# A six-group opening, with GpSimd rounding half of Wk and ScalarE issuing Wk's first two eighths

## The chip, the cores and the metric

The kernel runs on all 8 cores of one Trainium2 chip, each on its own two of the 16 sequences. The metric is the time of the slowest core in microseconds. Three runs of the kernel before gave 1645.03, 1645.33 and 1647.15 us, a median of 1645.33 us.

## The reference

x is 16 x 4096 x 1024 in float32 in the setup; as the program is built, a core takes S = 2 sequences of T tokens and processes NGG groups of 128 tokens (64 here, since each per-group instruction appears 64 times in the profile). Per sequence:

```python
xn = layernorm(x)
q, k, v = xn @ wq.T, xn @ wk.T, xn @ wv.T           # 16 heads of 64
qf, kf = elu(q) + 1, elu(k) + 1
attn = (qf @ (kf^T v)) / (qf . sum(kf) + 1e-6)       # linear attention
out = x + attn @ wo.T + bo
out += sigmoid(xr @ W_r.T) * (relu(xk @ W_k.T)**2 @ W_v.T)   # xr, xk mix xn with its predecessor
```

## The kernel before

The work has two phases. Phase 1 goes once over the 64 groups. It normalises each group of 128 tokens, turns it, computes K features and sums kf^T xn over the tokens. Phase 2 goes over tiles of 512 tokens with the other six weights. The change touches only the opening of phase 1 and the bounds of its chunks.

In phase 1 a group gg passes through these steps. SyncE loads 512 KB of tokens (`load_x`, L837) into one of four buffers. VectorE takes the statistics (`sums`, L420, two BATCH_NORM_STATS2; `moments`, L427), ScalarE computes the reciprocal deviation (`rstd`, L663 and L666), VectorE writes the normalised bf16 tokens (`apply`, L433). TensorE turns them (`x_transposes`, L190, 8 transposes), ScalarE copies them from PSUM to XF (`x_evacuate`, L675). TensorE multiplies XF by each half of Wk, 8 matmuls of 128x512 (`k_half`, L199). ScalarE computes the negative part and its exponential (`k_exp`, L686 and L689), VectorE adds the positive part (`k_feature`, L442), giving `kf_tm`.

When all groups of a chunk have features, TensorE computes 16 blocks of kf^T xn for the chunk (`m_block`, L226, one matmul per group of the chunk), and VectorE adds each into MT (`m_add`, L459 or L462). The blocks of a chunk are spread behind the K halves of the next chunk (`blocks_behind`). `CH` on L45 gives the chunks. A block needs the bank that `m_add` of the block two before it has read.

Wk comes in float32, in eight eighths of 512 KB: four for each half of its output columns, two rows of 512 columns each. SyncE issues all eight (`load_w`, L852) behind the first four token loads. Each eighth is rounded to bf16 by `w_cast` on two engines, one row on ScalarE (L656, semaphore `ac_wc`) and one on VectorE (L414, `dv_wc`). Chunk 0 is done eighth by eighth (`k_piece`, L214: two matmuls for one eighth and one group) for all four groups together, since four PSUM banks hold its sums. A semaphore waits on each rounded eighth. Until work is there, TensorE multiplies zeros (`zeros`, L258).

Each engine runs its instructions in the written order. A VectorE instruction that waits on a token load therefore holds everything written behind it. SyncE likewise: `load_x(gg)` for gg of 4 and more waits until group gg-4 has been applied, and what is issued behind it waits too.

GpSimd is free in the opening after its memsets (`gp_init`). From the first finished group on it sums kf_tm over groups (L807, L810) and issues small transfers of later weights.

Of the kernel before, what the change touches and what calls it, by code (L numbers as in the profile page):

```python
# [8 lines left out]
AF = mybir.ActivationFunctionType  # L9
# [16 lines left out]
    "dv_pad", "dv_mr", "dv_mk", "dv_p",  # L26
    "dv_qmin", "dv_qf", "dv_eps", "dv_rc", "dv_rec", "dv_qn", "dv_u", "dv_w", "dv_y",

    "ac_wc", "ac_ln", "ac_rstd", "ac_xt", "ac_krl", "ac_kexp",
    "ac_ar", "ac_ak", "ac_qexp", "ac_rl", "ac_ka", "ac_p", "ac_th",  # L30

    "gp_init", "gp_ks", "gp_ksb", "gp_xb",
]


def build(S, T):
# [5 lines left out]
    NGG = NTILES * GPT  # L42


    CH = ((0, 4), (4, 8), (12, 8), (20, 8), (28, 4), (32, 8), (40, 8), (48, 8), (56, 8))  # L45
    CHUNK = [n for n, (g0, size) in enumerate(CH) for _ in range(size)]
    FIRST = (0, 5)
    LAST = (4, 8)
    G0 = CH[0][1]
# [105 lines left out]
    def job(gg, h):  # L155

        return G0 * h + gg if gg < G0 else 2 * gg + h

    def k_bank(n):

        return (0, 1, 2, 7)[n % 4] if n < 2 * G0 else n % 3

    def k_bank_user(n):

        return n - 4 if n < 2 * G0 else 4 + n % 3 if n < 2 * G0 + 3 else n - 3

    def xslot(gg):
        return (gg + 4) % 20
# [14 lines left out]
    def tensor(pe):  # L183
# [9 lines left out]
        def k_half(gg, h):  # L193
            n, q = job(gg, h), gg // GPT % 2
            ts = slice(16 + gg % GPT * 128, 144 + gg % GPT * 128)
            pe.wait_ge(sem["ac_xt"], gg + 1)
            pe.wait_ge(sem["dv_kf"], k_bank_user(n) + 1)
            for c in range(NCH):
                m = pe.matmul(PS[k_bank(n)][:, :], XF[q][:, c, ts], WT["wk"][:, c, HS[h]],  # L199
                              start=(c == 0), stop=(c == NCH - 1))  # L200
            m.then_inc(sem["pe_k"], 1)

        def k_piece(p, gg):

            h, n = p // 4, job(gg, p // 4)
            ts = slice(16 + gg * 128, 144 + gg * 128)
            pe.wait_ge(sem["ac_wc"], p + 1)
            pe.wait_ge(sem["dv_wc"], p + 1)
            if p == 0:
                pe.wait_ge(sem["ac_xt"], gg + 1)  # L210
            if p == 4:
                pe.wait_ge(sem["dv_kf"], k_bank_user(n) + 1)
            for c in (2 * (p % 4), 2 * (p % 4) + 1):
                m = pe.matmul(PS[k_bank(n)][:, :], XF[0][:, c, ts], WT["wk"][:, c, HS[h]],  # L214
                              start=(c == 0), stop=(c == NCH - 1))
            if p % 4 == 3:
                m.then_inc(sem["pe_k"], 1)

        def m_block(n, b):
# [37 lines left out]
            for i in range(count):  # L257
                pe.matmul(PS[5][:, :], kvT[0][:, 0:128], kvT[0][:, 0:512], start=True, stop=True)  # L258

        zeros(24)  # L260
        pe.wait_ge(sem["d_id"], 16)
        x_transposes(0)
        zeros(6)
        x_transposes(1)
        zeros(2)
        for p in range(2):
            for gg in range(2):
                k_piece(p, gg)
        for gg in range(2, G0):
            x_transposes(gg)  # L270
        for gg in range(2, G0):
            for p in range(2):
                k_piece(p, gg)
        for p in range(2, 8):
            for gg in range(G0):
                k_piece(p, gg)
        m_blocks(0, 0, 2)
        x_transposes(G0)
        m_blocks(0, 2, 4)
        for gg in range(G0, NGG):  # L280
            for h in range(2):
                k_half(gg, h)
# [127 lines left out]
    def vector(dve):  # L410
# [34 lines left out]
        def m_add(n, b):  # L445
            mb, h, j = 16 * n + b, b // 8, b % 8
            dve.wait_ge(sem["pe_m"], mb + 1)
            if n in LAST:
                dve.wait_ge(sem["dv_m"], mb - 15)
                if n == LAST[0]:  # L450
                    dve.wait_ge(sem["ac_wc"], 8)
                else:
                    dve.wait_ge(sem["pe_kvt"], 3)
                dve.tensor_tensor(MTb[:, j, HS[h]], PS[4 + mb % 2][:, :], MT[:, j, HS[h]],
                                  ALU.add).then_inc(sem["dv_m"], 1)
            elif n in FIRST:
                if n > 0:
                    dve.wait_ge(sem["dv_m"], mb - 15)
                dve.tensor_copy(MT[:, j, HS[h]], PS[4 + mb % 2][:, :]).then_inc(sem["dv_m"], 1)  # L459
            else:  # L460
                dve.wait_ge(sem["dv_m"], mb - 15)
                dve.tensor_tensor(MT[:, j, HS[h]], PS[4 + mb % 2][:, :], MT[:, j, HS[h]],  # L462
                                  ALU.add).then_inc(sem["dv_m"], 1)
# [51 lines left out]
        sums(1)  # L515
        moments(1)
        apply(0)
        sums(2)
        moments(2)
        apply(1)  # L520
        sums(3)
        w_cast(0)
        moments(3)
        apply(2)
        w_cast(1)
        apply(3)
        w_cast(2)
        w_cast(3)
        k_feature(0, 0)
        w_cast(4)  # L530
        k_feature(1, 0)
        w_cast(5)
        k_feature(2, 0)
        w_cast(6)
        k_feature(3, 0)
        w_cast(7)
        sums(4)
        moments(4)
        apply(4)
        k_feature(0, 1)  # L540
        sums(5)
        k_feature(1, 1)
        moments(5)
        m_add(0, 0)
        k_feature(2, 1)
        apply(5)
        m_add(0, 1)
        k_feature(3, 1)
        sums(6)
        m_add(0, 2)  # L550
        moments(6)
        m_add(0, 3)
        dve.wait_ge(sem["d_mu"], 16)
        dve.tensor_scalar(omu, mu, -1.0, 1.0, ALU.mult, ALU.add)
# [95 lines left out]


    def scalar(act):
        def w_cast(i):
            act.wait_ge(sem["d_w%d" % i], 16)
            c = 2 * (i % 4)
            act.activation(WT["wk"][:, c, HS[i // 4]],  # L656
                           wst[i // 4][:, c, :], AF.Identity).then_inc(sem["ac_wc"], 1)

        def rstd(gg):
            act.wait_ge(sem["dv_mv"], gg + 1)  # L660
            if gg >= 4:
# [30 lines left out]
        def products(tj, c, pr, pk):  # L692
            if c == 0:
# [4 lines left out]
            act.activation(pk, XF[tj % 2][:, c, 16:528], AF.Identity,  # L698
                           scale=mu[:, NCH + c:NCH + c + 1]).then_inc(sem["ac_ak"], 1)

        act.wait_ge(sem["gp_init"], 1)

        act.activation(eT[0][:, 0:1], epsln, AF.Square)
        rstd(0)
        rstd(1)
        x_evacuate(0)
        rstd(2)
        x_evacuate(1)
        w_cast(0)
        rstd(3)  # L710
        w_cast(1)
        x_evacuate(2)
        w_cast(2)
        x_evacuate(3)
        w_cast(3)
        k_exp(0, 0)
        w_cast(4)
        k_exp(1, 0)
        w_cast(5)
        k_exp(2, 0)  # L720
        w_cast(6)
        k_exp(3, 0)
        w_cast(7)
        rstd(4)
        k_exp(0, 1)
        k_exp(1, 1)
        rstd(5)
        k_exp(2, 1)
        x_evacuate(4)
        k_exp(3, 1)  # L730
        for gg in range(G0, NGG):
            if gg + 2 < NGG:
                rstd(gg + 2)
            k_exp(gg, 0)
            if gg + 1 < NGG:
                x_evacuate(gg + 1)
            k_exp(gg, 1)
# [54 lines left out]
    def gpsimd(gp):  # L792
        gp.memset(kvT[0], 0.0)
        gp.memset(epsln, 1e-5)
        gp.memset(ones, 1.0)
        gp.memset(kvT[1], 0.0)
        for s in range(S):
            m = gp.memset(km[s], 0.0)
        m.then_inc(sem["gp_init"], 1)

        for gg in range(NGG):
            s, g = gg // NG, gg % NG
            gp.wait_ge(sem["dv_kf"], job(gg, 1) + 1)
            if g == 0:
                if s > 0:
                    gp.wait_ge(sem["gp_ksb"], s)
                gp.tensor_copy(ks, kf_tm[gg % 16]).then_inc(sem["gp_ks"], 1)  # L807
            else:
                gp.wait_ge(sem["gp_ks"], gg)
                gp.tensor_tensor(ks, ks, kf_tm[gg % 16], ALU.add).then_inc(sem["gp_ks"], 1)  # L810
            if g == NG - 1:
                gp.wait_ge(sem["gp_ks"], gg + 1)
                if s > 0:
                    gp.wait_ge(sem["pe_kvt"], 3 * s)
                gp.tensor_copy(ksb, ks).then_inc(sem["gp_ksb"], 1)
            if gg == 4:
                gp.wait_ge(sem["ac_wc"], 8)
                gp.wait_ge(sem["dv_wc"], 8)
            if 4 <= gg < 12:
                gp.dma_start(WT["wv"][:, gg - 4, :], w_h["wv"][:, gg - 4, :]).then_inc(sem["d_wv"], 16)  # L820
            if 12 <= gg < 52:
                nm, c = P2W[(gg - 12) // 8], (gg - 12) % 8
                gp.dma_start(wb_h[nm][:, c * C:(c + 1) * C], w_h[nm][:, c, :]).then_inc(sem["d_ws"], 16)
        gp.wait_ge(sem["d_bo"], 16)

        gp.wait_ge(sem["pe_q"], 2)
        for ga in range(NGG):
            gp.wait_ge(sem["d_r%d" % (ga % 3)], 16 * (ga // 3 + 1))
            gp.tensor_tensor(xb[ga % 3], xb[ga % 3], bo_bc, ALU.add).then_inc(sem["gp_xb"], 1)  # L829


    def sync(sp):
# [23 lines left out]
            sp.dma_start(WT[nm].rearrange("p c n -> p (c n)"),  # L856
                         wb_h[nm]).then_inc(sem["d_" + nm], 16)

        for gg in range(4):
            load_x(gg)  # L860
        for i in range(8):
            load_w(i)
        sp.dma_start(mu, mu_h).then_inc(sem["d_mu"], 16)
        for gg in range(NGG):
            if gg + 4 < NGG:
                load_x(gg + 4)
            if gg == NGG - 4:
# [127 lines left out]
```

## Time and profile before

| | before |
|---|---|
| median of 3 runs | 1645.33 us |
| profiled execution, device time | 1646.21 us |
| its span, slowest core (core 4) | 1644.7 us |
| spans of the eight cores | 1638.1 to 1644.7 us |
| granted TensorE clock, mean, by core | 0.994 (core 4) to 0.997 |
| TensorE busy | 1619.3 us (98%) |
| VectorE, ScalarE, GpSimd busy | 1113.2, 734.0, 323.9 us |
| DMA | 183.05 MB, mean 111 GB/s |

All rows are of core 4 unless they say otherwise. Times count from the span's start. In a timeline row the first number is the start, the second the duration of the merged group, and the brackets hold the idle time ahead of it with what ended it. Matmuls overlap, so the time from one matmul to the next is shorter than the duration of one.

### The profile page before, as it was taken

How to read it: one execution, taken by the hardware profiler on the slowest of the kernel's cores; microseconds unless marked ns; L12 is line 12 of the kernel's file. 1: busy time of each engine (PE TensorE's matmuls, PEld its weight loads, DVE VectorE, ACT ScalarE, POOL GpSimd, SP SyncE). 2: the span in 40 equal slices, each digit the busy share in tenths (PEclk: the TensorE clock that was granted, in tenths of full speed). 3: DMA queues.
4: the chain of work that ended last, by engine and by line, in shares of the span. 5: the costliest groups of instructions: out<-in, count | busy, mean ns of one | idle time of the engine just before them, and what ended most of it. 6: DMA issues, size and time to landing. Idle time of an engine off the chain costs nothing.

```text
span 1644.7 us, 25879 instructions; the slowest of 8 cores (1638.1 to 1644.7 us)
## 1 busy us (share of the span) xinstructions
PE 1619.3 (98%) x8016; PEld 745.5 (45%) x8016; DVE 1113.2 (68%) x1631; ACT 734.0 (45%) x1251; POOL 323.9 (20%) x188
## 2 busy tenths in 40 slices
PE   7999999999999999999999999999999999999998
PEld 3444444544444444444444444444444444444443
DVE  4766657666657667686676867767686776867654
ACT  4665545555544443434434343453434434343440
POOL 0443323333220202011111101102011111111101
PEclk9999999999999999999999999999999999999999
DMA  7586656865345332333223322332332233322321
GB/s 244 121 183 135 148 121 140 161 140 125 116 167 193 93 103 82 94 104 93 84 91 91 116 74 85 105 94 77 81 117 72 90 105 92 110 74 91 93 81 64
DMA packets 90133, 183.05 MB, mean 111 GB/s; under 512 B 6160, under 2 KB 57360, under 8 KB 89360
## 3 DMA queue, kind: packets, MB, share of 16 engines
q1 hardware_dynamic: 83088, 168.82, 34.2%
q0 software_dynamic: 6912, 12.59, 6.0%
q8 instruction: 68, 1.11, 0.3%
q14 instruction: 65, 0.53, 0.1%
HBM read 141.53 MB, written 62.91 MB: 124 GB/s over the span
## 4 chain that ended last, share of the span: by engine, by line
PE 94%; DVE 2%; DMA 2%; issue 1%; ACT 1%; SPq 0%; DVEq 0%; ACTq 0%
PE B L306 13%; PE B L226 13%; PE B L392 13%; PE B L378 13%; PE B L362 13%; PE B L199 13%; PE B L323 12%; PE B L190 2%; DMA ae<-rec 1%; PE B L214 1%; DVE B L619 1%; DVE qm L590 1%; PE B L334 1%; PE B L250 0%; PE B L347 0%
## 5 line engine op out<-in xcount | busy, mean ns | idle before, releaser
L829 POOL TENSOR_TENSOR xb<-xb,bo_bc 128x1024 f32<-128x1024 f32 x64 | 160.5, 2508 | 976.1 <-DMA xb<-x 926.0
L226 PE MATMUL B<-kf_tm,xn_tm 128*128 128x512 bf16 x1024 | 241.7, 380 | 4.0 <-DVE MT L459 4.0
L378 PE MATMUL B<-WT_wvf,k_act 128*128 128x512 bf16 x1024 | 239.3, 379 | 0.0
L362 PE MATMUL B<-WT_wr,xr 128*128 128x512 bf16 x1024 | 239.3, 379 | 0.0
L199 PE MATMUL B<-WT_wk,XF 128*128 128x512 bf16 x960 | 228.5, 381 | 1.0 <-ACT XF L675 1.0
L323 PE MATMUL B<-xk,WT_wkf 128*128 128x512 bf16 x1024 | 227.4, 379 | 0.0
L782 ACT ACTIVATE th<-B 128x512 f32<-128x512 f32 x128 | 76.1, 595 | 333.5 <-PE B L362 232.8
L306 PE MATMUL B<-XF,WT_wq 128*128 128x512 bf16 x1024 | 224.1, 379 | 0.0
L442 DVE SCALAR_TENSOR_TENSOR kf_tm<-B,ae 128x512 bf16<-128x512 f32 x128 | 88.5, 691 | 166.4 <-PE B L226 117.1
L810 POOL TENSOR_TENSOR ks<-ks,kf_tm 128x1024 f32<-128x1024 f32 x62 | 132.5, 2137 | 277.9 <-DVE kf_tm L442 277.7
L753 ACT ACTIVATE ae<-ae 128x512 f32<-128x512 f32 x128 | 80.1, 630 | 197.2 <-DVE ae L602 197.2
L226 PEld LDWEIGHTS B<-kf_tm,xn_tm 128*128 128x128 bf16 x1024 | 100.3, 98 | 126.0 <-issue 6.7
L362 PEld LDWEIGHTS B<-WT_wr,xr 128*128 128x128 bf16 x1024 | 100.2, 98 | 120.9 <-issue 0.2
L378 PEld LDWEIGHTS B<-WT_wvf,k_act 128*128 128x128 bf16 x1024 | 100.2, 98 | 120.8
L323 PEld LDWEIGHTS B<-xk,WT_wkf 128*128 128x128 bf16 x1024 | 99.0, 98 | 123.4 <-issue 5.9
L306 PEld LDWEIGHTS B<-XF,WT_wq 128*128 128x128 bf16 x1024 | 100.0, 98 | 120.1
L636 DVE SCALAR_TENSOR_TENSOR th<-th,B 128x512 f32<-128x512 f32 x128 | 87.6, 685 | 96.5 <-PE B L378 96.1
L590 DVE TENSOR_TENSOR qm<-qm,ae 128x512 bf16<-128x512 bf16 x128 | 52.2, 470 | 136.4 <-DMA ae<-rec 136.4
L686 ACT ACTIVATE ae<-B 128x512 f32<-128x512 f32 x128 | 76.3, 596 | 149.2 <-PE B L199 142.2
L199 PEld LDWEIGHTS B<-WT_wk,XF 128*128 128x128 bf16 x960 | 91.7, 98 | 101.9 <-issue 4.2
L648 DVE TENSOR_TENSOR xb<-th,xb 128x512 f32<-128x512 f32 x128 | 123.3, 963 | 13.4
L696 ACT ACTIVATE ae<-XF,mu_sb 128x512 f32<-128x512 bf16 x128 | 91.3, 714 | 77.4 <-DVE qm L590 64.0
(73 smaller groups left out, 1801.7 us busy)
## 6 DMA issues: line engine op xcount, KB each, us to landing
x_tm<-x SPq DMA_DIRECT2D x64, 512.0 KB, 6.1
xb<-x SPq DMA_DIRECT2D x64, 512.0 KB, 3.6
y<-xb SPq DMA_DIRECT2D x63, 512.0 KB, 2.7
xnt<-XF SPq DMA_DIRECT2D x16, 1024.0 KB, 8.9
ae<-rec SPq DMA_DIRECT2D x64, 256.0 KB, 5.4
XF<-xnt SPq DMA_DIRECT2D x14, 1056.0 KB, 8.3
wst<-wk SPq DMA_DIRECT2D x4, 512.0 KB, 11.5
WT_wv<-wk SPq DMA_DIRECT2D x4, 512.0 KB, 16.2
```

The costliest lines, as they stand in the source:

```text
L199: m = pe.matmul(PS[k_bank(n)][:, :], XF[q][:, c, ts], WT["wk"][:, c, HS[h]], start=(c == 0), stop=(c == NCH - 1))
L226: m = pe.matmul(PS[4 + mb % 2][:, :], xn_tm[xslot(gg)][:, j * 128:(j + 1) * 128], kf_tm[gg % 16][:, HS[h]], start=(gg == g0), stop=(gg == ...
L306: m = pe.matmul(PS[dc % 4][:, :], WT["wq"][:, c, dc * 128:(dc + 1) * 128], XF[q][:, c, 16:528], start=(c == 0), stop=(c == NCH - 1))
L323: m = pe.matmul(PS[4 + dc % 2][:, :], WT["wkf"][:, c, dc * 128:(dc + 1) * 128], xk[:, c, :], start=(c == 0), stop=(c == NCH - 1))
L362: m = pe.matmul(PS[par][:, :], xr[ti % 2][:, c, gs], WT["wr"][:, c, HS[par]], start=(c == 0), stop=(c == NCH - 1))
L378: m = pe.matmul(PS[2 + par][:, :], k_act[:, c, gs], WT["wvf"][:, c, HS[par]], start=(c == 0), stop=(c == NCH - 1))
L392: m = pe.matmul(PS[4 + par][:, :], qm[:, c, gs], PW[s][:, c, HS[par]], start=(c == 0), stop=(c == NCH - 1))
L442: dve.scalar_tensor_tensor(kf_tm[gg % 16][:, HS[h]], PS[k_bank(n)][:, :], 0.0, eT[n % 2], ALU.max, ALU.add).then_inc(sem["dv_kf"], 1)
L648: dve.tensor_tensor(xb[ga % 3][:, HS[par]], th[par], xb[ga % 3][:, HS[par]], ALU.add).then_inc(sem["dv_y"], 1)
L696: act.activation(pr, XF[tj % 2][:, c, 16:528], AF.Identity, scale=mu[:, c:c + 1]).then_inc(sem["ac_ar"], 1)
L810: gp.tensor_tensor(ks, ks, kf_tm[gg % 16], ALU.add).then_inc(sem["gp_ks"], 1)
L829: gp.tensor_tensor(xb[ga % 3], xb[ga % 3], bo_bc, ALU.add).then_inc(sem["gp_xb"], 1)
```

## The change

Chunks are cut as 6, 6, 6, 7, 7 groups instead of 4, 8, 8, 8, 4. Chunk 0 thus has six groups. The row of each eighth that ScalarE rounded goes to GpSimd, with a semaphore `gp_wc`; ScalarE's `w_cast` is gone. ScalarE issues the loads of eighths 0 and 1 on its own queue as its first instructions. SyncE issues x0, x1, x2, eighth 2, x3, eighth 3, x4, x5, eighths 4 to 7. The hand-written orders of TensorE, VectorE and ScalarE in the opening are rewritten; only the first half of columns of groups 0 to 3 is done in pieces. TensorE's zeros are 40 matmuls instead of 32.

```diff
-    CH = ((0, 4), (4, 8), (12, 8), (20, 8), (28, 4), (32, 8), (40, 8), (48, 8), (56, 8))
+    CH = ((0, 6), (6, 6), (12, 6), (18, 7), (25, 7), (32, 8), (40, 8), (48, 8), (56, 8))
...
         def k_half(gg, h):
+            if gg < G0:
+                pe.wait_ge(sem["gp_wc"], 4 * h + 4)
+                pe.wait_ge(sem["dv_wc"], 4 * h + 4)
...
-        zeros(24)
+        zeros(23)
         pe.wait_ge(sem["d_id"], 16)
         x_transposes(0)
-        zeros(6)
+        zeros(3)
         x_transposes(1)
         zeros(2)
-        for p in range(2):
-            for gg in range(2):
-                k_piece(p, gg)
-        for gg in range(2, G0):
-            x_transposes(gg)
-        for gg in range(2, G0):
-            for p in range(2):
-                k_piece(p, gg)
-        for p in range(2, 8):
-            for gg in range(G0):
-                k_piece(p, gg)
-        m_blocks(0, 0, 2)
+        for gg in range(2):
+            k_piece(0, gg)
+            k_piece(1, gg)
+        zeros(2)
+        k_piece(2, 0)
+        k_piece(2, 1)
+        x_transposes(2)
+        zeros(4)
+        for p in range(3):
+            k_piece(p, 2)
+        for gg in range(3):
+            k_piece(3, gg)
+        x_transposes(3)
+        zeros(2)
+        for p in range(4):
+            k_piece(p, 3)
+        x_transposes(4)
+        zeros(4)
+        x_transposes(5)
+        k_half(4, 0)
+        k_half(5, 0)
+        k_half(0, 1)
+        k_half(1, 1)
+        k_half(2, 1)
+        m_block(0, 0)
+        k_half(3, 1)
+        m_block(0, 1)
+        k_half(4, 1)
+        m_block(0, 2)
         x_transposes(G0)
-        m_blocks(0, 2, 4)
+        k_half(5, 1)
+        m_block(0, 3)
...
# VectorE, after sums(0), moments(0), sums(1), moments(1), apply(0)
+        w_cast(0)
+        apply(1)
+        w_cast(1)
         sums(2)
         moments(2)
-        apply(1)
+        w_cast(2)
+        apply(2)
         sums(3)
-        w_cast(0)
         moments(3)
+        w_cast(3)
+        apply(3)
+        sums(4)
+        moments(4)
+        sums(5)
+        moments(5)
+        apply(4)
+        k_feature(0, 0)
+        apply(5)
+        w_cast(4)
+        w_cast(5)
+        k_feature(1, 0)
+        w_cast(6)
+        k_feature(2, 0)
+        w_cast(7)
+        k_feature(3, 0)
+        k_feature(4, 0)
+        sums(6)
+        moments(6)
...
# ScalarE
+        for i in range(2):
+            cs = slice(2 * i, 2 * i + 2)
+            act.dma_start(wst[0][:, cs, :], w_h["wk"][0, :, cs, :]).then_inc(sem["d_w%d" % i], 16)
         act.wait_ge(sem["gp_init"], 1)
...
# GpSimd, behind gp_init
+        for i in range(8):
+            gp.wait_ge(sem["d_w%d" % i], 16)
+            c = 2 * (i % 4)
+            gp.tensor_copy(WT["wk"][:, c, HS[i // 4]],
+                           wst[i // 4][:, c, :]).then_inc(sem["gp_wc"], 1)
...
# SyncE
-        for gg in range(4):
-            load_x(gg)
-        for i in range(8):
+        load_x(0)
+        load_x(1)
+        load_x(2)
+        load_w(2)
+        load_x(3)
+        load_w(3)
+        load_x(4)
+        load_x(5)
+        for i in range(4, 8):
             load_w(i)
```

ScalarE's new order is rstd(0), rstd(1), x_evacuate(0), x_evacuate(1), rstd(2), x_evacuate(2), rstd(3), x_evacuate(3), rstd(4), k_exp(0,0), rstd(5), x_evacuate(4), k_exp(1,0), x_evacuate(5), k_exp(2,0) to k_exp(5,0), rstd(6), k_exp(0,1), k_exp(1,1), rstd(7), k_exp(2,1) and so on.

## Rows read from the trace of the kernel before

**Rows 1.** Profile page, part 1: engine busy, share of the span.

```profile
PE 1619.3 (98%) x8016; PEld 745.5 (45%) x8016; DVE 1113.2 (68%) x1631; ACT 734.0 (45%) x1251; POOL 323.9 (20%) x188
```

**Rows 2.** TensorE's groups by line: busy, mean ns, idle before and its releasers.

```profile
L226 PE MATMUL B<-kf_tm,xn_tm 128*128 128x512 bf16 x1024 | 241.7, 380 | 4.0 <-DVE MT L459 4.0
...
L214 PE MATMUL B<-WT_wk,XF 128*128 128x512 bf16 x64 | 17.2, 419 | 7.1 <-DVE kf_tm L442 2.8 <-DVE WT_wk L414 1.6 <-ACT WT_wk L656 1.6
```

**Rows 3.** Timeline of TensorE, 0 to 90 us.

```profile
3.61 7.44 PE L258 MATMUL B<-kvT 128*128 128x512 bf16 x24 [3.61 <-POOL km L798]
10.89 0.61 PE L190 MATMUL B<-ident_sb,xn_tm 128*128 128x128 bf16 x8
...
15.48 1.91 PE L214 MATMUL B<-WT_wk,XF 128*128 128x512 bf16 x8 [1.57 <-ACT WT_wk L656]
...
31.56 7.56 PE L214 MATMUL B<-WT_wk,XF 128*128 128x512 bf16 x26 [0.71 <-DVE kf_tm L442]
...
46.35 1.86 PE L226 MATMUL B<-kf_tm,xn_tm 128*128 128x512 bf16 x4 [2.59 <-DVE MT L459]
...
53.16 1.89 PE L199 MATMUL B<-WT_wk,XF 128*128 128x512 bf16 x8
54.89 1.03 PE L226 MATMUL B<-kf_tm,xn_tm 128*128 128x512 bf16 x4
...
88.46 1.89 PE L199 MATMUL B<-WT_wk,XF 128*128 128x512 bf16 x8 [0.52 <-ACT XF L675]
```

**Rows 4.** Stretches of the opening: TensorE busy (instructions), granted clock, DMA share, GB/s.

```profile
2.00:4.00 2.00, 0.39 (x2) 1.00 0.80 201
...
16.00:18.00 2.00, 2.00 (x21) 1.00 0.96 193
...
24.00:26.00 2.00, 1.01 (x5) 1.00 1.02 394
...
28.00:30.00 2.00, 0.56 (x3) 0.59 0.94 324
...
46.00:52.00 6.00, 5.65 (x14) 0.50 0.24 87
```

**Rows 5.** DMA issues at 1.5, 3.0, 5.7 and 13.0 us: size, us to landing.

```profile
x_tm<-x SPq DMA_DIRECT2D x1, 512.0 KB, 5.1
...
x_tm<-x SPq DMA_DIRECT2D x1, 512.0 KB, 9.2
...
wst<-wk SPq DMA_DIRECT2D x1, 512.0 KB, 12.4
...
x_tm<-x SPq DMA_DIRECT2D x1, 512.0 KB, 15.9
```

**Rows 6.** Timeline of VectorE, 6 to 26 us.

```profile
6.72 1.29 DVE L420 BATCH_NORM_STATS2 bnst<-x_tm 128x6 f32<-128x512 f32 x2 [6.72 <-DMA x_tm<-x]
8.11 0.21 DVE L427 BATCH_NORM_AGGREGATE mv<-bnst 128x2 f32<-128x12 f32 x1
...
9.72 0.79 DVE L433 TENSOR_SCALAR xn_tm<-x_tm,mv,rsd 128x1024 bf16<-128x1024 f32 x1
...
25.24 0.69 DVE L442 SCALAR_TENSOR_TENSOR kf_tm<-B,ae 128x512 bf16<-128x512 f32 x1 [6.59 <-ACT ae L689]
```

**Rows 7.** Timeline of ScalarE, 8 to 24 us.

```profile
8.80 0.20 ACT L666 ACTIVATE rsd<-lnv 128x1 f32<-128x1 f32 x1
...
11.60 1.02 ACT L675 ACTIVATE XF<-B 128x1024 bf16<-128x1024 bf16 x1 [1.11 <-PE B L190]
...
23.82 0.60 ACT L686 ACTIVATE ae<-B 128x512 f32<-128x512 f32 x1 [2.90 <-PE B L214]
```

**Rows 8.** Groups by line: GpSimd's float32 to bf16 cast, and VectorE's.

```profile
L815 POOL CAST ksb<-ks 128x1024 bf16<-128x1024 f32 x2 | 2.3, 1144 | 0.3 <-POOL ks L810 0.2
...
L414 DVE CAST WT_wk<-wst 128x512 bf16<-128x512 f32 x4 | 1.7, 422 | 1.6 <-DMA wst<-wk 1.6
```

**Rows 9.** Timeline of TensorE near 1185 us, in phase 2.

```profile
1185.67 3.69 PE L392 MATMUL B<-WT_wv,qm 128*128 128x512 bf16 x9 [2.10 <-DVE qm L590]
```

More of the change, by code:

```diff
@@ L27 @@
     "dv_qmin", "dv_qf", "dv_eps", "dv_rc", "dv_rec", "dv_qn", "dv_u", "dv_w", "dv_y",
-    "ac_wc", "ac_ln", "ac_rstd", "ac_xt", "ac_krl", "ac_kexp",
+    "ac_ln", "ac_rstd", "ac_xt", "ac_krl", "ac_kexp",
     "ac_ar", "ac_ak", "ac_qexp", "ac_rl", "ac_ka", "ac_p", "ac_th",
-    "gp_init", "gp_ks", "gp_ksb", "gp_xb",
+    "gp_init", "gp_wc", "gp_ks", "gp_ksb", "gp_xb",
 ]
@@ L163, in k_bank_user @@
     def k_bank_user(n):
-        return n - 4 if n < 2 * G0 else 4 + n % 3 if n < 2 * G0 + 3 else n - 3
+        return n - 4 if n < 2 * G0 else 2 * G0 - 4 + n % 3 if n < 2 * G0 + 3 else n - 3
     def xslot(gg):
@@ L203, in k_piece @@
         def k_piece(p, gg):
-            h, n = p // 4, job(gg, p // 4)
+            n = job(gg, 0)
             ts = slice(16 + gg * 128, 144 + gg * 128)
-            pe.wait_ge(sem["ac_wc"], p + 1)
+            pe.wait_ge(sem["gp_wc"], p + 1)
             pe.wait_ge(sem["dv_wc"], p + 1)
@@ L210, in k_piece @@
                 pe.wait_ge(sem["ac_xt"], gg + 1)
[L211 to L214, printed above, removed]
+            for c in (2 * p, 2 * p + 1):
+                m = pe.matmul(PS[k_bank(n)][:, :], XF[0][:, c, ts], WT["wk"][:, c, HS[0]],
                               start=(c == 0), stop=(c == NCH - 1))
-            if p % 4 == 3:
+            if p == 3:
                 m.then_inc(sem["pe_k"], 1)
@@ L450, in m_add @@
                 if n == LAST[0]:
-                    dve.wait_ge(sem["ac_wc"], 8)
+                    dve.wait_ge(sem["gp_wc"], 8)
                 else:
@@ L517, in vector @@
         apply(0)
+        w_cast(0)
+        apply(1)
+        w_cast(1)
         sums(2)
         moments(2)
-        apply(1)
+        w_cast(2)
+        apply(2)
         sums(3)
-        w_cast(0)
         moments(3)
-        apply(2)
-        w_cast(1)
+        w_cast(3)
         apply(3)
[L527 to L536, printed above, removed]
         sums(4)
         moments(4)
+        sums(5)
+        moments(5)
         apply(4)
+        k_feature(0, 0)
[10 more added lines that the diff above has]
+        moments(6)
+        k_feature(5, 0)
         k_feature(0, 1)
-        sums(5)
+        apply(6)
         k_feature(1, 1)
-        moments(5)
+        sums(7)
+        moments(7)
+        k_feature(2, 1)
         m_add(0, 0)
-        k_feature(2, 1)
-        apply(5)
+        apply(7)
+        sums(8)
+        moments(8)
+        k_feature(3, 1)
         m_add(0, 1)
-        k_feature(3, 1)
-        sums(6)
+        k_feature(4, 1)
         m_add(0, 2)
-        moments(6)
+        k_feature(5, 1)
         m_add(0, 3)
@@ L652, in scalar @@
     def scalar(act):
[L653 to L657, printed above, removed]
         def rstd(gg):
@@ L706, in scalar @@
         x_evacuate(0)
+        x_evacuate(1)
         rstd(2)
-        x_evacuate(1)
-        w_cast(0)
+        x_evacuate(2)
         rstd(3)
-        w_cast(1)
-        x_evacuate(2)
-        w_cast(2)
         x_evacuate(3)
-        w_cast(3)
+        rstd(4)
         k_exp(0, 0)
-        w_cast(4)
+        rstd(5)
+        x_evacuate(4)
         k_exp(1, 0)
-        w_cast(5)
+        x_evacuate(5)
         k_exp(2, 0)
-        w_cast(6)
         k_exp(3, 0)
-        w_cast(7)
-        rstd(4)
+        k_exp(4, 0)
+        k_exp(5, 0)
+        rstd(6)
         k_exp(0, 1)
         k_exp(1, 1)
-        rstd(5)
+        rstd(7)
         k_exp(2, 1)
-        x_evacuate(4)
         k_exp(3, 1)
+        k_exp(4, 1)
+        x_evacuate(6)
+        k_exp(5, 1)
         for gg in range(G0, NGG):
@@ L816, in gpsimd @@
             if gg == 4:
-                gp.wait_ge(sem["ac_wc"], 8)
+                gp.wait_ge(sem["gp_wc"], 8)
                 gp.wait_ge(sem["dv_wc"], 8)
@@ L857, in load_p2w @@
                          wb_h[nm]).then_inc(sem["d_" + nm], 16)
-        for gg in range(4):
-            load_x(gg)
-        for i in range(8):
+        load_x(0)
[7 more added lines that the diff above has]
+        for i in range(4, 8):
             load_w(i)
         sp.dma_start(mu, mu_h).then_inc(sem["d_mu"], 16)
-        for gg in range(NGG):
+        for gg in range(2, NGG):
             if gg + 4 < NGG:
```

## Prediction

> **What bounds the kernel.** The page's first part comes first: TensorE is busy 1619.3 us of 1644.7 [rows 1]. No other engine is above 68%. So a change can gain only where TensorE idles, multiplies zeros, or runs at its lower clock. TensorE's groups by line place the idle time: 7.1 us stand ahead of the pieces of chunk 0 and 4.0 ahead of the blocks of M [rows 2], both in the opening. The timeline then gives the price of work. Eight matmuls start at 53.16 and the next group at 54.89 [rows 3], which is 0.216 us each at full clock. The first zeros and the first blocks after a drop need about 0.43 each (4 in 1.86) [rows 3]. A turn of 8 transposes costs about 0.45.
>
> I compare loss at a mark. At 53.16 us the kernel has done 72 K matmuls, 20 M matmuls and 6 turns. That is 92 x 0.216 + 6 x 0.45 = 22.6 us, so **30.6 us are lost** before the mark. From there on TensorE has hardly a gap. The loss is 10.9 us until the first turn [rows 3], 11.1 us of gaps [rows 2] behind it, and the rest is low clock, zeros and the tails of matmuls. The granted clock is 0.59 from 28 to 30 us and 0.50 from 46 to 52 us [rows 4], each time after thin work on TensorE. A fall costs twice: 26 matmuls from 31.56 take 7.4 us instead of 5.6 [rows 3], and what starts at 46.35 runs at half speed for some 6 us.
>
> **The change, part by part.** The matmuls that count are the same in number; the zeros are 40 instead of 32, which matter only where they delay something. I walk the new order with steps from the rows. From landing of tokens to `moments` is 1.4 us, from `moments` to the finished rstd 0.9 (8.11 to 9.00), `apply` 0.8 [rows 6, 7]. From the start of a turn to the copied XF is 1.75 us (10.89 to 12.62) [rows 3, 7]. From the start of a K relu to the end of its feature is 2.1 us (23.82 to 25.93) [rows 6, 7], and ScalarE is held 1.2 of them. A semaphore takes about 0.15.
>
> *Loads.* Before, x0 landed at 6.6 us, x3 at 12.2, the eighth transfer (Wk's eighth 3) at 18.1 and the fourteenth (x5) at 28.9 [rows 5]. The DMA engines are 80% busy from 2 us on and 96% at 16 to 18 us [rows 4]. Two more transfers in flight at the start must therefore push the tokens back. With w0 and w1 beside x0 and x1, the four land when four transfers are moved, so x1 lands at about 12.1 instead of 8.1. This hurts, because VectorE's order has sums(1) ahead of apply(0). The Trainium skill, DMA: Bandwidth & Descriptors, section Issuing engines are not separate DMA queues, says that DMAs interleave on the same 16 engines whichever engine issued them. By that rule the own queue gives no bandwidth, and the trace's busy share agrees. The other bound is that SyncE's queue keeps its speed and x1 lands at 8.1. I take 12.1, since the engines are nearly full. The transfers behind keep their ranks: w3 18.1, w7 28.9. Issuing two loads costs ScalarE nothing, as it waits until 3.55 us for GpSimd's memsets.
>
> *First turn.* sums(1) from 12.2, moments 13.6, apply(0) 13.7 to 14.5, turn 14.65. The 23 zeros end near 10.7, so TensorE stands for about 3.9 us. In this trace a lone wait of 2.10 us was followed by 9 matmuls in 3.7 us, half speed [rows 9], and 2.59 us by half speed too [rows 3]. So I expect the lower clock (1.2 GHz) from here. The low stretches in the rows last 3.7 us [rows 9] to about 6 us [rows 4]. Taking 3.7: turn 0, three zeros, turn 1 and two zeros last to 18.4. At full clock they would be over at 16.6.
>
> *Pieces.* 8 matmuls to 20.15, two zeros 20.6, 4 matmuls 21.45, turn 2 at 21.45. Its copy is ready at 23.2, and 12 matmuls run from 23.3 to 25.9. Turn 3 at 25.9, copy ready 27.65, 8 matmuls from 27.75 to 29.5, turn 4 at 29.5. ScalarE does rstd(4) behind the copy of group 3 (27.55 to 28.15), then k_exp(0,0), whose feature ends at 30.25; rstd(5) lies between, so apply(5) runs 30.2 to 31.0. Turn 5 at 31.15, k_half(4,0) 31.6 to 33.3, and k_half(5,0) from 33.5, when its copy is there, to 35.25.
>
> *GpSimd's casts.* Its float32 to bf16 cast of 1024 columns takes 1.14 us [rows 8], so 0.57 for 512. Eighth 3 is ready by 18.9 and needed at 24.6; eighth 7 by 29.7. They hide. VectorE's own cast of eighth 7 is behind k_feature(2,0) in its order, so at 35.3 to 35.7, and k_half(0,1) waits for it until 35.85: 0.6 us lost. Casts removed from ScalarE free 8 x 0.5 us there, already in the walk.
>
> *First blocks.* Three K halves to 41.05, block 0 to 42.35, K half, block, K half to 47.1. Block 2 needs m_add(0,0), which on VectorE is behind k_feature(2,1), whose k_exp is behind rstd(7) and thus behind sums(7). I get 48.35, 1.2 us lost. Then block 2, turn 6, k_half(5,1) and block 3 to **53.1**. By then 96 + 24 matmuls and 7 turns are done, 29.1 us of work. Loss is 24.0 us against 30.6: a gain of 6.6.
>
> *Later.* Before, groups 10 and 11 had no block left behind them, and TensorE waited twice 0.52 us for XF (one of them at 88.46) [rows 3]. With 6 groups all 12 halves carry a block, so 1.0 us goes. Blocks of 6 or 7 matmuls ask VectorE for at most 2.7 adds a group of 7.4 us. One group costs it 1.3 + 0.2 + 0.8 + 2 x 0.7 + 2.7 x 0.7 = 5.6 us, so nothing new waits. Phase 2 is untouched.
>
> The sum is 1646.2 - 6.6 - 1.0 = 1638.6 us for the profiled execution, which lies 0.9 above the median. Against the median that is **1637.7 us**.
>
> **Rivals.**
>
> *A, tokens not pushed back* (x1 at 8.1). The first turn is at 10.9 and no clock drop follows. The pieces then wait for the eighths at 15.3 and 18.1, and turn 3 stands 2.8 us earlier than in the shared case without a drop (B, gain 9.3). Total gain 12.1: 1633.2. For it: ScalarE may start late or the queues may not share equally. Against it: 80 to 100% busy DMA engines.
>
> *B, shared, but the clock stays up*: the walk ends 1.7 us earlier (16.6 for 18.4 above), gain 9.3, 1636.0. For it: a wait of 1.57 us at 15.48 [rows 3] left the clock alone. Against it: 2.10 us did not.
>
> *C, GpSimd and VectorE block each other.* VectorE casts 512 float32 in 0.42 us, its statistics of as many need 0.65, so the cast runs in a faster way [rows 6, 8]. No row shows such an operation beside one of GpSimd. If each held the other, at most the casts of w1 (about 12.1, beside the statistics) and w2 (15.3, beside apply(1)) would lie on the path, 2 x 0.57 = 1.1 us: 1638.8. The others have slack. The Trainium skill, SBUF — State Buffer, section SBUF: two separate sides, has this rule: a VectorE operation in a two-port mode and GpSimd take the shared port pair exclusively, for a whole instruction. What hangs on that rule is rival C's mechanism, and no row here shows it.
>
> *D, a second fall of the clock or a longer low stretch.* Half of a low stretch is lost where TensorE has work. If the first one lasts 6 us instead of 3.7, 1.2 us go; if the gaps near 30 us bring another fall, 1.8 us. Both give 1640.7, and one more fall on the slowest of eight cores 1642.5. With a lock as in C it ends within 0.2% of before.
>
> *E, slower.* The place is the DMA stream of the opening. One queue moved between 193 and 394 GB/s [rows 4]. If two interleaved streams held it at the low end all along, 14 transfers (7.4 MB) at 193 GB/s would end near 42 us instead of 28.9. k_half(0,1) needs eighth 7 and would start at about 43 instead of 35.85. That is 7.2 us lost, plus half of a 6 us low stretch after the wait, 3.0: loss 34.2 against 30.6, less the 1.0, so 1648. It ends slower than before from a delay of 4.6 us on, eighth 7 at 39.4, which is a mean rate of about 207 GB/s.
>
> *F, the change does not do what it says*: x4 and x5, now ahead of eighths 4 to 7, would only trade places and the opening would still wait as before. The walk has TensorE waiting under 4 us in total behind 20 us, where before it was about 8, so I give this little.
>
> **How the numbers follow.** Forecast as walked (1637.7): 0.45. A 0.22, B 0.08, C 0.08, D 0.09, E and its like 0.05, F (near 1645) 0.03. The low end of the range is A, 1632.8; the high end is D with a core's own extra fall, 1642.5. A measurement of this kernel tells about 0.2%, 3.3 us, from no change. Faster by more: 0.45 + 0.22 + 0.08 + 0.08 and a little over a third of D, 0.86. Within: the rest of D and F, 0.08. Slower: E and what falls of the clock may add, 0.06.
>
> **What would show it.** In the changed profile: x1 landing near 12 and the first statistics pair of group 1 only then; a gap of some 3.9 us ahead of the second turn group (L190); granted clock below 1.00 between 14 and 20 us and at 1.00 near 45 us; no piece waiting for GpSimd; k_half(0,1) near 36 us; the third block of M waiting about 1 us for VectorE; block 3 over at 53; no gap near 88. A first turn at 11 us would make A right. A wait for GpSimd's cast, or DMA rates near 200 GB/s until 40 us, would break the forecast.

## The result, and the profile after

| | before | after |
|---|---|---|
| median of 8 runs each | 1644.87 us | 1640.53 us |
| ratio | | 0.9975, interval 0.9964 to 0.9986 |
| profiled execution, its own time | 1646.21 us | 1640.31 us |
| its span, slowest core | 1644.7 us (core 4) | 1638.8 us (core 3) |
| first product of phase 2, mean of 8 cores | 506.6 us | 502.3 us |

The change is 4.1 us faster by the ratio, with an interval of 2.3 to 5.9 us. One of the eight runs after took 1868.74 us, with the four cores of one die at a lower clock; the median counts it, the ratio leaves it out. The forecast was 7.6 us faster, 1637.7, in a range of 1632.8 to 1642.5. The last row is a marker that I use throughout: the start of the first matmul with Wq, which begins phase 2. It moved by 4.3 us in the mean of the cores, so the whole gain is in phase 1, as forecast. A second profile of the same kernel gave 502.0. The marker leaves out phase 2, which the change does not touch and which took 1131.9 to 1138.0 us on the cores of the kernel before, 1132.5 to 1135.7 on those of the changed one.

The page of the changed kernel, its first part, answers to [rows 1]. TensorE is busy 4 us less, though it multiplies 8 more products of zeros. Its mean granted clock is 0.998 on core 3, against 0.994 on core 4 before: less of its work runs at the low clock.

```profile
PE 1615.1 (99%) x8024; PEld 745.5 (45%) x8024; DVE 1115.3 (68%) x1631; ACT 731.3 (45%) x1243; POOL 330.8 (20%) x196
```

The timeline of TensorE on the slowest core, core 3, answers to [rows 3].

```profile
3.61 6.70 PE L259 MATMUL B<-kvT 128*128 128x512 bf16 x23 [3.61 <-POOL km L824]
16.93 1.01 PE L190 MATMUL B<-ident_sb,xn_tm 128*128 128x128 bf16 x8 [6.62 <-DVE xn_tm L452]
17.74 1.49 PE L259 MATMUL B<-kvT 128*128 128x512 bf16 x3
...
20.61 1.89 PE L215 MATMUL B<-WT_wk,XF 128*128 128x512 bf16 x8
...
38.25 5.34 PE L202 MATMUL B<-WT_wk,XF 128*128 128x512 bf16 x24 [0.47 <-DVE WT_wk L433]
...
50.74 1.46 PE L227 MATMUL B<-kf_tm,xn_tm 128*128 128x512 bf16 x6 [1.11 <-DVE MT L478]
...
55.72 1.46 PE L227 MATMUL B<-kf_tm,xn_tm 128*128 128x512 bf16 x6 [1.35 <-DVE MT L478]
```

TensorE stands for 6.62 us ahead of the first turn. The small waits of the prediction's walk through the new order are there to about a tenth of a us: 0.47 us for VectorE's cast of eighth 7 (0.6 in the walk), 1.11 us ahead of block 2 (1.2). Ahead of block 3 there are 1.35 us that the walk does not have.

The stretches of the same core (TensorE busy, granted clock, DMA share, GB/s), and below them one of core 2, answer to [rows 4].

```profile
2.00:4.00 2.00, 0.39 (x2) 1.00 0.55 74
...
14.00:16.00 2.00, 0.00 (x0) 0.50 0.99 383
18.00:20.00 2.00, 2.00 (x12) 0.50 0.78 152
20.00:22.00 2.00, 2.00 (x10) 0.88 1.00 285
...
46.00:52.00 6.00, 4.89 (x23) 1.00 0.32 90
```

```profile
2.00:4.00 2.00, 0.38 (x2) 1.00 0.77 178
```

The clock falls during the wait and is back near 20 us. From 46 to 52 us it stays at 1.00, where [rows 4] have the kernel before at 0.50. Both hold on all eight cores: the clock falls between 13.2 and 15.1 us and is back between 17.7 and 21.5.

The DMA issues of core 3 at 1.07, 1.5, 1.5 and 2.0 us (size, us to landing) answer to [rows 5].

```profile
wst<-wk ACTq DMA_DIRECT2D x1, 512.0 KB, 6.7
...
wst<-wk ACTq DMA_DIRECT2D x1, 512.0 KB, 10.6
x_tm<-x SPq DMA_DIRECT2D x1, 512.0 KB, 10.3
...
x_tm<-x SPq DMA_DIRECT2D x1, 512.0 KB, 12.4
```

w0 lands at 7.8, x0 at 11.8 (6.6 before), w1 at 12.1 and x1 at 14.4 us.

### The profile page after: what moved, and what is told of

Its sections match the earlier page's. It is cut to its first block, busy times and chain, and to the rows that moved or that the text cites. A ratio compares the mean times of both kernels' runs of the same rounds, so it can differ in the third digit from the quotient of the medians.

```text
span 1638.8 us, 25883 instructions; the slowest of 8 cores (1634.0 to 1638.8 us)
## 1 busy us (share of the span) xinstructions
PE 1615.1 (99%) x8024; PEld 745.5 (45%) x8024; DVE 1115.3 (68%) x1631; ACT 731.3 (45%) x1243; POOL 330.8 (20%) x196
## 3 DMA queue, kind: packets, MB, share of 16 engines
q8 instruction: 68, 1.11, 0.3%
## 4 chain that ended last, share of the span: by engine, by line
PE 93%; DMA 2%; DVE 2%; issue 1%; ACT 1%; SPq 0%; DVEq 0%; ACTq 0%
PE B L325 13%; PE B L227 13%; PE B L411 13%; PE B L397 13%; PE B L381 13%; PE B L202 12%; PE B L342 12%; PE B L190 2%; DMA ae<-rec 1%; DMA x_tm<-x 1%; DVE B L648 1%; DVE qm L619 1%; PE B L353 1%; PE B L215 0%; PE B L251 0%
## 5 line engine op out<-in xcount | busy, mean ns | idle before, releaser
L202 PE MATMUL B<-WT_wk,XF 128*128 128x512 bf16 x992 | 233.9, 379 | 0.5 <-DVE WT_wk L433 0.5
```

## The experiments

Ratios are to the kernel before on the same chip. "Marker" is the start of phase 2 in the profiled execution, mean of eight cores: 506.6 before, 502.3 and 502.0 in two profiles of the changed kernel. e1, e2, e3 and e5 ran on one chip, and there the ratios show 1.4 to 5.3 us more speed than the markers, measured against 506.6 (e1: 11.5 by the ratio, 8.0 by the marker). On the other chips the two agree within 1.3 us. The kernel before was not profiled on that chip, so the reason is open, and what these four gain or lose is read from the marker first.

**e1, one queue.**

```diff
 # ScalarE
-        for i in range(2):
-            cs = slice(2 * i, 2 * i + 2)
-            act.dma_start(wst[0][:, cs, :], w_h["wk"][0, :, cs, :]).then_inc(sem["d_w%d" % i], 16)
 # SyncE
         load_x(0)
         load_x(1)
+        load_w(0)
+        load_w(1)
         load_x(2)
```

> The changed kernel, but all eighths of Wk are issued by SyncE, in the order x0, x1, w0, w1, x2, w2, x3, w3. Theory (the second queue costs): the changed kernel's tokens land late (x0 11.8, x1 14.4 us on core 3, against 6.6 and 8.1 before) because two transfers of Wk travel beside them and because the stream starts slower with two queues (74 GB/s from 2 to 4 us against 201). Then here x0 lands near 6.6, the first turn comes near 11 us instead of 14.4 to 16.9, the clock stays at 1.00 to 20 us, and the kernel gains 3 to 5 us on the changed one (about 1636). Rival (the slow start has another cause, such as the order of transfers or the neighbours' traffic, and the eighths only trade places with the tokens): x0 lands at 9 us or later here too, or the later landings of w0 and w1 hold the pieces by as much as the tokens gain, and the time stays at 1640.5.

Ratio 0.993 (0.9917 to 0.9944), marker 498.6. The two halves of the theory fared differently. The timeline of TensorE and the first stretch of the slowest core (core 7):

```profile
11.49 0.61 PE L190 MATMUL B<-ident_sb,xn_tm 128*128 128x128 bf16 x8
...
13.46 2.10 PE L215 MATMUL B<-WT_wk,XF 128*128 128x512 bf16 x8
...
50.80 1.46 PE L227 MATMUL B<-kf_tm,xn_tm 128*128 128x512 bf16 x6 [1.34 <-DVE MT L478]
```

```profile
2.00:4.00 2.00, 0.39 (x2) 1.00 0.80 109
4.00:6.00 2.00, 2.00 (x6) 1.00 1.11 270
```

The first turn is at 11.2 to 11.6 us on every core, the first piece at 13.3 to 14.0 instead of 18.2 to 20.6, and no clock falls. But the stream starts slowly here too, on most cores. In seven profiles, the kernel before among them, some cores move 72 to 110 GB/s from 2 to 4 us and others 170 to 220. "A slower start with two queues" is refuted. What costs is that the transfers share. On core 7 here x0, x1, w0 and w1 land at 7.4, 8.8, 10.0 and 12.9 us. In the changed kernel, on core 3, they land at 11.8, 14.4, 7.8 and 12.1. Two queues bring w0 and w1 forward by 2.2 and 0.8 us only, and put both tokens back, by 4.4 and 5.6. A single queue in the order w0, x0, w1, x1 was not run, so how much of this is the queue and how much the place of w0 and w1 ahead of the tokens is not split.

**e2, the second queue alone, in the kernel before.**

```diff
 # ScalarE, ahead of its wait for gp_init
+        for i in range(2):
+            cs = slice(2 * i, 2 * i + 2)
+            act.dma_start(wst[0][:, cs, :], w_h["wk"][0, :, cs, :]).then_inc(sem["d_w%d" % i], 16)
 # SyncE, behind x0 to x3
-        for i in range(8):
+        for i in range(2, 8):
             load_w(i)
```

> The kernel before with one part of the change alone: eighths 0 and 1 issued by ScalarE on its own queue, the other six by SyncE as before. Theory (the second queue costs): x0 lands near 11 us instead of 6.6, the first turn comes near 14 us or later, GB/s from 2 to 4 us is below 100, and the kernel is 2 to 4 us slower than before (1647 to 1649). Rival (the queue is harmless): x0 within 1.5 us of before, time within 1 us of before; eighths 0 and 1 were waited for at 15.5, so it could even gain 1 us.

Ratio 1.0023 (1.0013 to 1.0033), marker 511.8. Slower by 3.8 us, 5.2 by the marker. The theory holds, but for its slow stream: four cores moved over 180 GB/s from 2 to 4 us. The timeline of TensorE on the slowest core, core 1, shows the late first turn and, behind it, the late first pieces (15.9 us on this core before).

```profile
16.41 1.01 PE L190 MATMUL B<-ident_sb,xn_tm 128*128 128x128 bf16 x8 [5.55 <-DVE xn_tm L433]
...
22.83 1.91 PE L214 MATMUL B<-WT_wk,XF 128*128 128x512 bf16 x8 [1.34 <-ACT WT_wk L656]
```

**e4, GpSimd's casts alone, in the kernel before.**

```diff
-            act.activation(WT["wk"][:, c, HS[i // 4]],
-                           wst[i // 4][:, c, :], AF.Identity).then_inc(sem["ac_wc"], 1)
 # GpSimd, behind gp_init
+        for i in range(8):
+            gp.wait_ge(sem["d_w%d" % i], 16)
+            c = 2 * (i % 4)
+            gp.tensor_copy(WT["wk"][:, c, HS[i // 4]],
+                           wst[i // 4][:, c, :]).then_inc(sem["gp_wc"], 1)
```

> The kernel before with one part of the change alone: GpSimd rounds the eight rows that ScalarE rounded, ScalarE's casts are gone, nothing else moves. Theory (the casts lay on ScalarE's path to the first pieces and between its k_exp): the first piece moves from 15.5 to about 14.7 us, the waits near 27 to 31 us shrink by 0.5 us a feature, together 2 to 3 us gain: ratio 0.9985. Rival (four banks and the six-engine chain bound the opening, the casts are hidden): within 1 us of before.

Ratio 0.9983 (0.9974 to 0.9992), marker 503.6. The theory holds: 2.8 us by the ratio, 3.0 by the marker. In the mean of the cores the first piece moves by 0.4 us only (15.73 to 15.29) and the first block of M by 3.0 (39.50 to 36.47), so the gain arises between the two, where ScalarE's casts stood among its k_exp.

**e3, more zeros.**

```diff
-        zeros(23)
+        zeros(52)
```

> The changed kernel with 52 instead of 23 products of zeros ahead of the first turn, so that TensorE has work until about 16.5 us. Theory (the clock's fall costs): granted clock 1.00 from 12 to 22 us, the first turn at the same time as in the changed kernel (14.4 to 16.9, or 16.5 where the zeros end later), the pieces begin about 1.5 us after the first two turns sooner, gain of 1.5 to 2 us on the changed kernel. Rival (the fall is hidden behind waits for copies and eighths): the last block of chunk 0 ends at the same time and the kernel stays at 1640.5.

Ratio 0.9956 (0.9941 to 0.997), marker 501.8. The first turn came at 17.0 us in the mean, against 15.55 in the changed kernel, because the zeros last to 16.3 and more. From the first turn to block 3 it took 37.2 us against 39.15 (54.70 less 15.55, means of eight cores). The granted clock stayed at 1.00 on all cores. So the low clock costs 2.0 us, near the 1.8 of the walk. Most of that is given back here by the later first turn, and the marker moves by 0.4. By the marker the expected net gain of 1.5 to 2 us did not come. The ratio is from another chip than the changed kernel's; I rest nothing on it.

**e5, GpSimd's sum behind apply(7).**

```diff
             gp.wait_ge(sem["dv_kf"], job(gg, 1) + 1)
+            if gg == 2:
+                gp.wait_ge(sem["dv_xn"], 8)
```

> The changed kernel, but GpSimd's third sum of kf_tm waits until group 7 is applied. In the changed kernel VectorE's apply of group 7 takes 2.37 us beside a GpSimd sum (0.80 elsewhere), and block 3 of M then waits 1.35 us for VectorE, on every core. Theory (the two engines exclude each other): apply(7) takes 0.8 us here, the wait ahead of block 3 falls from 1.35 to under 0.3 us, and the kernel gains 1 us. Rival (the long apply has another cause, such as a wait for its tokens): apply(7) stays at 2.4 us and the wait stays.

Marker 500.7, 1.5 us earlier. First the changed kernel's VectorE and GpSimd on core 3, from the two timelines:

```profile
50.52 2.37 DVE L452 TENSOR_SCALAR xn_tm<-x_tm,mv,rsd 128x1024 bf16<-128x1024 f32 x1
...
57.89 1.72 DVE L583 TENSOR_SCALAR omu<-mu_sb 128x16 f32<-128x16 f32 x1
```

```profile
50.20 2.13 POOL L842 TENSOR_TENSOR ks<-ks,kf_tm 128x1024 f32<-128x1024 f32 x1 [1.99 <-DVE kf_tm L461]
55.18 4.40 POOL L842 TENSOR_TENSOR ks<-ks,kf_tm 128x1024 f32<-128x1024 f32 x2 [2.85 <-DVE kf_tm L461]
```

Then VectorE, GpSimd and TensorE in e5, on core 3 too:

```profile
51.22 0.80 DVE L452 TENSOR_SCALAR xn_tm<-x_tm,mv,rsd 128x1024 bf16<-128x1024 f32 x1
...
52.23 6.67 POOL L844 TENSOR_TENSOR ks<-ks,kf_tm 128x1024 f32<-128x1024 f32 x3 [3.30 <-DVE xn_tm L452]
...
54.91 1.46 PE L227 MATMUL B<-kf_tm,xn_tm 128*128 128x512 bf16 x6
```

In the changed kernel GpSimd's sum ends at 52.33, and apply(7), started at 50.52, ends at 52.89, 0.56 us later. It is so on all eight cores. With the sum moved apply(7) takes 0.80, and block 3 does not wait. In e5 GpSimd starts right behind, and runs beside VectorE's statistics and features without lengthening them.

A small operation shows the hold more plainly. VectorE's TENSOR_SCALAR of 16 columns, started at 57.89 while GpSimd sums, takes 1.72 us and ends 0.03 us after the sum. In e5 it starts at another point of a sum, takes 1.02 us, and again ends 0.03 us after it, as it does on every core of both.

The ratio of e5 was 0.9932 (0.9918 to 0.9947), more than 1.5 us explain. A part of the rest lies in phase 2, where TensorE waited 1.5 us a core in this profile and 3.2 in the changed kernel's; no part of the edit is there. What is left is the excess of this chip's ratios, named above.

**e6, the second queue started later.**

```diff
-        for i in range(2):
-            ...
         act.wait_ge(sem["gp_init"], 1)
+        for i in range(2):
+            ...
```

> The changed kernel, but ScalarE issues its two loads after GpSimd's memsets (3.6 us) instead of at 1.1 us. Same queue, same transfers, only later. Theory (the queue shares the DMA engines equally with the tokens, and what costs is that two eighths travel beside x0 and x1): x0 is nearly through when the second queue starts, lands near 7 us, x1 near 10, the first turn comes at 11.5 to 13 us, the clock does not fall, and the time is 2 to 4 us below the changed kernel, near the one-queue version. Rival (a second queue costs by being there): x1 stays at 12 or later and the gain is under 1 us.

Ratio 0.9978 (0.9969 to 0.9987), marker 502.5: no gain, although the tokens are early. The timelines of TensorE and VectorE on the slowest core:

```profile
11.38 0.61 PE L190 MATMUL B<-ident_sb,xn_tm 128*128 128x128 bf16 x8 [0.58 <-DVE xn_tm L452]
11.82 0.81 PE L259 MATMUL B<-kvT 128*128 128x512 bf16 x3
16.08 1.01 PE L190 MATMUL B<-ident_sb,xn_tm 128*128 128x128 bf16 x8 [3.44 <-DVE xn_tm L452]
```

```profile
14.49 0.43 DVE L433 CAST WT_wk<-wst 128x512 bf16<-128x512 f32 x1 [3.26 <-DMA wst<-wk]
```

x0 and x1 are there by 9 us. Now w0 is late, at 12.8 to 14.7 us, as it travels beside x2, w2, x3 and w3, and w_cast(0) holds apply(1). The clock, which was not to fall, fell on seven of the eight cores. Both sides were partly wrong: a second queue does not cost by being there, and starting it later does not help.

**e9, e6 with apply(1) ahead of w_cast(0).**

```diff
-        w_cast(0)
         apply(1)
+        w_cast(0)
         w_cast(1)
```

> As e6 (ScalarE issues its two loads at 3.6 us), but VectorE applies group 1 ahead of its cast of eighth 0. In e6 the first turn came at 10.5 to 11.5 us but the second at 14.7 to 16.2, behind w_cast(0), since w0 landed at 13 to 14.6. Theory (in e6 the order of VectorE held the second turn, not the queue): the second turn comes at 12 to 13 us, but the first piece still needs w0 and stays at 14 to 15.5; the time between the second turn and the pieces is idle, the clock falls on some cores; 0.5 to 1.5 us below e6, ratio about 0.997. Rival (the second queue delays the tokens by itself): the second turn stays behind 14 us.

Ratio 0.9983 (0.9973 to 0.9993), marker 503.4. The second turn came at 11.5 to 12.5 us on all cores, so VectorE's order had held it. The pieces then wait for w0 and w1, as the timeline of TensorE shows on the slowest core:

```profile
14.89 0.59 PE L215 MATMUL B<-WT_wk,XF 128*128 128x512 bf16 x2 [1.84 <-POOL WT_wk L830]
18.71 2.72 PE L215 MATMUL B<-WT_wk,XF 128*128 128x512 bf16 x6 [3.23 <-POOL WT_wk L830]
```

The clock fell on all eight cores. The expected small gain on e6 did not come.

**e8, apply(0) ahead of sums(1), in the changed kernel.**

```diff
-        sums(1)
-        moments(1)
         apply(0)
+        sums(1)
+        moments(1)
```

> The changed kernel with one order undone on VectorE: apply(0) now stands ahead of sums(1). In the changed kernel the first turn waits for x1, which lands 2 to 2.6 us behind x0. Theory (what holds the opening is the landing of x1 and w0, whatever VectorE does first): the first turn comes 1 to 1.8 us earlier, the second at the same time as before, the pieces of group 1 and all behind them do not move, ratio to before stays at 0.9975 to 0.998. Rival (the prediction's step, that sums(1) ahead of apply(0) costs): everything moves up by 1.5 us and the ratio falls to 0.997 or lower.

Ratio 0.9977 (0.9967 to 0.9987), marker 502.6. The first turn is at 12.3 to 15.4 us, the first piece at 17.2 to 20.1 against 18.2 to 20.6 in the changed kernel. So sums(1) ahead of apply(0) is not what holds the opening. x1 and the two eighths are.

**c and e7, the changed kernel again, and a version made of the findings.** c is unedited. e7 is e1 and e5 together with two more exchanges on VectorE:

```diff
+        m_add(0, 0)
         k_feature(2, 1)
-        m_add(0, 0)
...
+        w_cast(7)
         k_feature(2, 0)
-        w_cast(7)
```

> The changed kernel itself, unedited, beside the three below. Expected ratio to the kernel before: 0.9975, as measured, since e1 to e5 ran on a chip where the kernel before took 1647.2 us.

> One queue as in e1, GpSimd's third sum held behind apply(7) as in e5, and on VectorE m_add(0,0) ahead of k_feature(2,1) and w_cast(7) ahead of k_feature(2,0). Theory (the waits of 1.10 and 1.34 us ahead of blocks 2 and 3 and of 0.47 us ahead of k_half(0,1) are VectorE's order and its exclusion by GpSimd): all three fall under 0.2 us, and the kernel is 2.5 to 3 us below e1, ratio to before about 0.9915. Rival (TensorE then waits for the next thing, a copy or a feature, at the same place): at most 1 us below e1.

c gave 0.998 (0.9971 to 0.9989), which agrees with the first measurement. e7 gave **0.9935** (0.9922 to 0.9947), median 1633.87 us against 1641.62 for c and 1644.78 for the kernel before on the same chip. Its marker is 496.5, 2.1 us below e1, where 2.5 to 3 were expected. TensorE's waits from 0 to 100 us (total, times, longest), first of the changed kernel on core 3, then of e7 on core 7:

```profile
PE B L190 <- DVE xn_tm L452: 7.1, 2, 6.6
...
PE B L227 <- DVE MT L478: 2.5, 2, 1.3
PE B L215 <- ACT XF L698: 1.2, 2, 0.8
PE B L202 <- DVE WT_wk L433: 0.5, 1, 0.5
```

```profile
PE B L190 <- DVE xn_tm L452: 1.7, 3, 0.9
PE B L215 <- ACT XF L698: 1.2, 2, 0.8
PE B L227 <- DVE MT L478: 0.8, 1, 0.8
PE B L215 <- POOL WT_wk L827: 0.6, 2, 0.3
```

The wait ahead of block 2 is gone and that for eighth 7 too. Block 3 still waits 0.6 to 1.0 us on every core (0.8 on core 7), so the expectation that all three fall under 0.2 was too optimistic. No sum of GpSimd lengthens apply(7) here (0.80 us). The m_add that block 3 needs is behind k_feature(2,1), apply(7) and the statistics of group 8 in VectorE's order.

## Why the prediction was right or wrong

**The place and the sign** were right. TensorE lost its time in the opening, the loss shrank there, and the clock's fall near 45 us is gone.

**Loads: the term that was mis-sized.** The walk let x1 land at 12.1, where the fourth transfer of the kernel before had landed on core 4. In the changed profile it landed at 11.9 to 12.4 on four cores and at 13.3 to 14.4 on the other four, 14.4 on core 3. The first turn, forecast for 14.65, came at 14.43, 14.85, 14.86 and 15.00 on four cores and at 15.89 to 16.93 on the other four. The time is that of the slowest core, and in this profile the late four ended last (spans of 1636.1 to 1638.8 us against 1634.0 to 1635.1). Those late cores moved 74 to 91 GB/s from 2 to 4 us, the early ones 178 to 201. In the control c one core with 190 was late as well, so the early rate is not the whole cause; why the cores differ stays open. The same spread is in the kernel before with little effect, where x0 landed by 7 us on every core, the zeros lasted until near 11 and the first turn came at 10.4 to 11.6. On core 3 the term is worth 2.3 us. The reason that the walk gives for the harm, sums(1) ahead of apply(0), holds for the first turn alone: e8 undoes that order, the first turn comes 1.7 us earlier in the mean, and the marker stays at 502.6.

The choice between the bounds itself (pushed back, not A) was right. The Trainium skill, DMA: Bandwidth & Descriptors, section Issuing engines are not separate DMA queues, says that transfers interleave on the same 16 engines whoever issues them. By that rule a second queue brings no bandwidth, and the traces agree: over the first 15 us the cores moved 236 GB/s in the mean in the changed kernel and 233 with one queue (e1). It changes what arrives when. That costs 3.7 us by the marker between e1 and the changed kernel, and in e2 5.2 us by the marker, 3.8 by the ratio. x0 took 10.3 us instead of 5.1 [rows 5].

**Clock.** The fall was forecast, with 1.8 us. It was seen on all cores, and e3 prices it at 2.0 us. Rival B is out, and of rival D the longer low stretch, which would have made it 3.0.

**Pieces and casts.** GpSimd's casts took 0.61 us, or 0.69 to 1.32 beside VectorE's cast or scaling, against 0.57, and no piece waited for them in the changed kernel. So rival C's hold is there among the casts as well, where it costs nothing. The gaps of 0.40 and 0.83 us for copies, of 0.53 for apply(5) and of 0.47 for eighth 7 are those of the walk (0.5, 0.9, 0.3, 0.6). The gain of freeing ScalarE (e4: 2.8 us) is in the walk only as part of the whole.

**First blocks: one wait missed.** Block 2 waited 1.11 us, forecast 1.2. Block 3 waited 1.35 us, forecast none. Its cause is rival C's mechanism in another place: I had put its price on GpSimd's casts, and not on GpSimd's sums, which the change moves beside apply(7). e5 shows it: without the overlap the wait is gone. The walk charged nothing for the sums and gave no reason. The Trainium skill, SBUF — State Buffer, section SBUF: two separate sides, has the exclusion for a whole instruction. The 1.72 us of the 16-column operation, ended 0.03 us behind the sum, agree with it, and so do the 2.37 us of apply(7).

**Later.** The two gaps of 0.52 us are gone; from 57 us to the end of phase 1 no core has a wait.

The sum, on core 3: block 3 began at 55.7 instead of 51.8. Of the 3.9 us, 2.3 are the loads, 1.35 the exclusion, 0.3 the rest. The forecast gain of 7.6 less 3.9 is 3.7. Core 3's phase 2 began 3.7 us earlier than its own before, and 3.3 earlier than that of core 4, from which the walk starts; the last 0.4 has no term. The times are nearer to the forecast than this, by luck. The forecast rests on core 4's profile, where phase 2 took 1138.0 us, the most of the eight cores (TensorE waited 5.2 us there); on core 3 after it took 1135.4. So the profiled times are 1.7 us apart (1640.3, forecast 1638.6), where the walk was 3.9 us off at block 3.

**Rivals.** A did not happen, but e1, with the tokens on time, is near it: 1635.8, and 8.0 us earlier than before by the marker. A's own price was 1633.2, 12.1 us of gain (the range's low end, ascribed to A, is 0.4 lower), and it too lacks the wait ahead of block 3 (1.34 us in e1). D's range held the result by its size, not by its cause: the low clock did not come twice. E is out: eighth 7 landed at 31.7 us on core 3 (28.9 in the walk, about 42 in E). So is F, as the opening did get shorter.

## What to carry to other kernels

When the DMA engines are full, issue transfers in one queue in the order in which they are needed; here a second queue brought its own two loads little forward and made the two tokens late. Walk a staged opening on the core whose data land last. The core that the profile shows is the one that ended last, and core 4 before ended last for its phase 2 while its tokens were among the early ones. Leave slack for the spread of landings between cores. When work moves to GpSimd or moves in time, list what VectorE does beside every GpSimd instruction, since a scaling on VectorE may stand until GpSimd is done.

## What the runs showed of the hardware

- A VectorE TENSOR_SCALAR of 1024 float32 columns took 2.37 us beside a GpSimd TENSOR_TENSOR of 2.13 us, and 0.80 us without. One of 16 columns took 0.50 to 1.9 us, as it always ended 0.03 us after the sum beside it. VectorE's statistics and features were not lengthened beside such a sum.
- A 32 KB load (the identity matrix for the turns) took 3.8 to 5.5 us in the changed kernel, where two 512 KB loads of another queue were started with it or just behind, against 1.7 to 2.5 us in one queue (before, e1). I had not expected the small one to wait.
- The DMA rate from 2 to 4 us differed between cores by about a factor of two or more in seven profiles (74 and 201 GB/s in the changed kernel). In all but e1's exactly one core of each pair (0 and 1, 2 and 3, 4 and 5, 6 and 7) moved under 110 GB/s. It mattered only where the first turn waited for tokens.
